# Four convolution pairs of a fused FFN kernel from TensorE to ScalarE and GpSimd

## The edit

From the third group on, pairs 4, 8, 10 and 14 no longer go through TensorE. ScalarE makes their middle tap and bias into an fp32 buffer, as for the nine others; GpSimd makes the two outer taps as four products (one for each side and block, 256 columns, fp16 in, fp32 out), adds the two sides (512 columns, fp32) and adds that to the buffer (512 columns, fp32). The SiLU reads the buffer. There are five such buffers instead of four, and two tap buffers for GpSimd. TensorE keeps pairs 0, 6 and 7.

```diff
--- before.py
+++ after.py
@@ -44,10 +44,12 @@
 
 V_STEPS = {1: (1, 2), 2: (1, 2), 3: (1, 1), 5: (1, 2), 9: (1, 2), 11: (1, 2),
            12: (2, 2), 13: (2, 2), 15: (1, 1)}
-NYV = 4
-T_PAIRS = [n for n in range(NP) if n not in V_PAIRS]
+P_PAIRS = [4, 8, 10, 14]
+NYV = 5
+Y_PAIRS = sorted(V_PAIRS + P_PAIRS)
+T_PAIRS = [n for n in range(NP) if n not in Y_PAIRS]
 FULL = 2
-DIAG = T_PAIRS + V_PAIRS
+DIAG = T_PAIRS + Y_PAIRS
 
 
 def pe_index(i, n):
@@ -69,8 +71,18 @@
     return len(V_PAIRS) * (i - FULL) + V_PAIRS.index(n)
 
 
-def v_pair(q):
-    return FULL + q // len(V_PAIRS), V_PAIRS[q % len(V_PAIRS)]
+def p_index(i, n):
+
+    return len(P_PAIRS) * (i - FULL) + P_PAIRS.index(n)
+
+
+def y_index(i, n):
+
+    return len(Y_PAIRS) * (i - FULL) + Y_PAIRS.index(n)
+
+
+def y_pair(q):
+    return FULL + q // len(Y_PAIRS), Y_PAIRS[q % len(Y_PAIRS)]
 
 
 def on_pe(i, n):
@@ -155,6 +167,9 @@
     yv_at = diag_at + len(T_PAIRS) * 6 * 128 * 2
     yv = [at("yv%d" % i, [128, 2, GT], F32, yv_at + 8 * GT * i)
           for i in range(NYV)]
+    tap = [at("tap%d" % i, [128, 2, GT], F32, yv_at + 8 * GT * (NYV + i))
+           for i in range(2)]
+    assert yv_at + 8 * GT * (NYV + 2) <= diag_at + 8192 * 3
     w2q_at = top
     w2q = sbuf("w2q", [128, HC, D], F8)
     q_at = top
@@ -219,7 +234,7 @@
     psCD = [ps["C"], ps["D"]]
     psE, psF, psG, psH = ps["E"], ps["F"], ps["G"], ps["H"]
 
-    names = ["yc", "yd", "yw", "const", "xl", "xr", "st",
+    names = ["yc", "yd", "yw", "tp", "tsum", "pd", "const", "xl", "xr", "st",
              "vs", "cst", "sum1", "ab1", "w1m", "w1q", "w2m", "w2q", "bn", "xq",
              "dgs", "hev", "amd", "dgr", "qm", "hq", "qf", "att", "su", "sx",
              "fin", "acc",
@@ -393,11 +408,11 @@
                 return
             j = DIAG.index(n)
             q = pe_index(i, n)
-            if n == 0:
+            if n == (0 if i < FULL else T_PAIRS[0]):
                 t.wait_ge(S["rh"], i + 1)
                 if i == 2:
                     t.wait_ge(S["re2"], 1)
-            if n % 2 == 0:
+            if n % 2 == 0 or not on_pe(i, n - 1):
                 t.wait_ge(S["lh"], 8 * i + n // 2 + 1)
             if i == 0:
                 t.wait_ge(S["dg"], n + 1)
@@ -716,9 +731,10 @@
 
             q = v_index(i, n)
             c = 2 * n + cc
-            y = yv[q % NYV][:, cc, :]
+            yq = y_index(i, n)
+            y = yv[yq % NYV][:, cc, :]
             if cc == 0:
-                v.wait_ge(S["yc"], q + 1)
+                v.wait_ge(S["yc"], yq + 1)
                 v.wait_ge(S["rh"], min(i + 1, NG))
                 if i == 2:
                     v.wait_ge(S["re2"], 1)
@@ -880,7 +896,8 @@
                         state(e, 0)
                 for back in (2, 1):
                     u = k0 - back
-                    if 0 <= u < 16 * NG and not on_pe(u // 16, u % 16):
+                    if (0 <= u < 16 * NG and not on_pe(u // 16, u % 16)
+                            and u % 16 in V_PAIRS):
                         for cc in range(2):
                             if V_STEPS[u % 16][cc] == back:
                                 conv_v(u // 16, u % 16, cc)
@@ -981,8 +998,11 @@
             if n == 0:
                 s.wait_ge(S["rh"], min(i + 2, NG))
             if not on_pe(i, n):
-                q = v_index(i, n)
-                s.wait_ge(S["yd"], q + 1)
+                q = y_index(i, n)
+                if n in P_PAIRS:
+                    s.wait_ge(S["pd"], p_index(i, n) + 1)
+                else:
+                    s.wait_ge(S["yd"], v_index(i, n) + 1)
                 s.activation(out=ring[i % 3][:, 2 * n:2 * n + 2, 2:GT + 2],
                              in_=yv[q % NYV][:, :, :],
                              func=AF.Silu).then_inc(S["sil"], 1)
@@ -998,14 +1018,14 @@
 
         def center(i, n):
 
-            q = v_index(i, n)
+            q = y_index(i, n)
             s.wait_ge(S["hev"], 16 * i + n + 1)
             if q < NYV:
 
-                over = V_PAIRS[(8 * GT * (q + 1) - 1) // 1536]
+                over = Y_PAIRS[(8 * GT * (q + 1) - 1) // 1536]
                 s.wait_ge(S["pcv"], pe_index(FULL - 1, over) + 1)
             else:
-                pi, pn = v_pair(q - NYV)
+                pi, pn = y_pair(q - NYV)
                 s.wait_ge(S["sil"], 16 * pi + pn + 1)
             for cc in range(2):
                 c = 2 * n + cc
@@ -1178,6 +1198,40 @@
                 gp.tensor_copy(out=ring[i % 3][:, cs, 1],
                                in_=ring[(i + 1) % 3][:, cs, GT + 1]).then_inc(S["lh"], 1)
 
+        def conv_p(i, n):
+
+            q = p_index(i, n)
+            if q == 0:
+
+                over = Y_PAIRS[(8 * GT * (NYV + 2) - 1) // 1536]
+                gp.wait_ge(S["pcv"], pe_index(FULL - 1, over) + 1)
+            else:
+                gp.wait_ge(S["pd"], q)
+            gp.wait_ge(S["yc"], y_index(i, n) + 1)
+            gp.wait_ge(S["rh"], min(i + 1, NG))
+            if i == 2:
+                gp.wait_ge(S["re2"], 1)
+            gp.wait_ge(S["lh"], 8 * i + n // 2 + 1)
+            for side in range(2):
+                for cc in range(2):
+                    c = 2 * n + cc
+                    o = 1 + 2 * side
+                    inst = gp.tensor_scalar(
+                        out=tap[side][:, cc, :],
+                        in0=ring[i % 3][:, c, o:o + GT],
+                        scalar1=convw[:, 3 * c + 2 * side:3 * c + 2 * side + 1],
+                        scalar2=None, op0=ALU.mult)
+            inst.then_inc(S["tp"], 1)
+            gp.wait_ge(S["tp"], q + 1)
+            gp.tensor_tensor(out=tap[0][:, :, :], in0=tap[0][:, :, :],
+                             in1=tap[1][:, :, :],
+                             op=ALU.add).then_inc(S["tsum"], 1)
+            gp.wait_ge(S["tsum"], q + 1)
+            y = yv[y_index(i, n) % NYV]
+            gp.tensor_tensor(out=y[:, :, :], in0=y[:, :, :],
+                             in1=tap[0][:, :, :],
+                             op=ALU.add).then_inc(S["pd"], 1)
+
         for p in phases:
             if p == -1:
                 gp.wait_ge(S["cst"], 2)
@@ -1198,6 +1252,9 @@
                             op=ALU.mult).then_inc(S["dg"], 1)
                 if 1 <= p <= NG and m % 2 == 1:
                     left_edge(p - 1, m // 2)
+                u = 16 * (p - 1) + m - 1
+                if (16 * FULL <= u < 16 * NG and u % 16 in P_PAIRS):
+                    conv_p(u // 16, u % 16)
                 if m == 7 and 0 <= p + 2 < NG:
                     newton(p + 2)
                 if p == 2 and m == 8:
```

## What the kernel has to compute

```python
xn = layernorm(x)                                  # x: 16 x 2048 x 1024, fp32
s = attention_with_decay(xn)                       # low-rank, small beside the rest
h = bit_linear(xn, w1)                             # 1024 -> 4096, int8 rows x ternary weights
h = depthwise_conv1d(h, conv_w, conv_b)            # 3 taps along the sequence, per channel
h = silu(h)
g = silu(bit_linear(h, w2))                        # 4096 -> 1024
return x + s * g
```

## Baseline

| | before |
|---|---|
| time, median of 3 | 1209.31 us (1209.09 to 1209.67) |
| profiled execution's own time | 1209.13 us |
| its span on the slowest core | 1207.6 us |
| TensorE busy | 1077.6 us (89%) |
| VectorE busy | 968.1 us (80%) |
| ScalarE busy | 763.8 us (63%) |
| GpSimd busy | 152.6 us (13%) |
| chain that ended last | PE 77%, DVE 7%, DMA 4%, issue 4%, POOL 4%, ACT 2% |
| centre tap on ScalarE, one block | 589 ns |
| SiLU of a pair from SBUF / of one block from PSUM | 630 ns / 470 to 472 ns |
| VectorE's outer tap, one block | 478 to 484 ns |
| VectorE's eviction of a pair from PSUM | 686 ns |

### One profiled run, no edit

One profiled execution on the slowest core, in us unless ns is written; L12 is line 12 of the kernel. 1 busy time (PEld: TensorE's weight loads), 2 busy tenths in 40 slices (PEclk: granted clock), 3 DMA queues, 4 the chain that ended last, 5 costly groups with the idle time before them and its releaser, 6 DMA issues.

```text
span 1207.6 us, 24472 instructions; the slowest of 8 cores (1202.7 to 1207.6 us)
## 1 busy us (share of the span) xinstructions
PE 1077.6 (89%) x7878; PEld 753.3 (62%) x7910; DVE 968.1 (80%) x1714; ACT 763.8 (63%) x1251; POOL 152.6 (13%) x389
## 2 busy tenths in 40 slices
PE   1147677899999999999999999999999999999887
PEld 1035466676776777777676767777677676766333
DVE  3768667848889898989888888989898988878873
ACT  4456788666767667675757675767666675636630
POOL 0003820201102020202010110102020200000000
PEclk9998899899999999999999999999999999999999
DMA  8965826211211112121102121211212110011111
GB/s 281 337 226 198 277 101 214 88 36 36 71 36 50 58 36 71 36 71 36 51 21 71 36 71 36 71 36 36 71 36 71 36 36 25 12 36 49 57 65 58
DMA packets 20028, 97.90 MB, mean 81 GB/s; under 512 B 1984, under 2 KB 1984, under 8 KB 14400
## 3 DMA queue, kind: packets, MB, share of 16 engines
q1 hardware_dynamic: 19904, 96.35, 23.4%
HBM read 79.56 MB, written 16.78 MB: 80 GB/s over the span
## 4 chain that ended last, share of the span: by engine, by line
PE 77%; DVE 7%; DMA 4%; issue 4%; POOL 4%; ACT 2%; SPq 1%; DVEq 0%; POOLq 0%; ACTq 0%
PE psE L424 17%; PE psF L424 17%; PE psA L385 16%; PE psB L385 16%; PE psD L410 3%; PE psC L410 3%; DMA sb_raw<-w1r 3%; POOL sb_diag L1193 2%; DMA sb_raw<-w2r 1%; PE psG L471 1%; SPq L287 1%; PE psG L361 1%; PE psH L361 1%; DVE sb_h L775 1%; DVE sb_bst L612 1%
## 5 line engine op out<-in xcount | busy, mean ns | idle before, releaser
L424 PE MATMUL psE<-sb_w2q,sb_h 128*128 128x512 fp8e4 x1024 | 388.0, 379 | 12.3 <-ACT sb_g L1049 6.6
L424 PE MATMUL psF<-sb_w2q,sb_h 128*128 128x512 fp8e4 x1024 | 388.1, 379 | 0.0
L385 PE MATMUL psA<-sb_xqT,sb_w1q 128*128 128x256 bf16 x2048 | 251.9, 278 | 8.0 <-DVE sb_h L709 6.1
L385 PE MATMUL psB<-sb_xqT,sb_w1q 128*128 128x256 bf16 x2048 | 246.2, 274 | 11.6 <-DVE sb_h L709 11.6
L385 PEld LDWEIGHTS psA<-sb_xqT,sb_w1q 128*128 128x128 fp8e4 x2048 | 203.4, 100 | 59.0 <-issue 9.4
L385 PEld LDWEIGHTS psB<-sb_xqT,sb_w1q 128*128 128x128 fp8e4 x2048 | 200.4, 98 | 60.2 <-issue 13.6
L424 PEld LDWEIGHTS psE<-sb_w2q,sb_h 128*128 128x128 f16 x1024 | 100.1, 98 | 114.2 <-issue 17.6
L775 DVE TENSOR_TENSOR sb_h<-sb_h,sb_rb 128x1024 int16<-128x1024 f16 x128 | 156.3, 1221 | 8.5 <-ACT sb_rb L908 3.3
L424 PEld LDWEIGHTS psF<-sb_w2q,sb_h 128*128 128x128 f16 x1024 | 100.1, 98 | 96.8
L730 DVE SCALAR_TENSOR_TENSOR sb_yv<-sb_h,sb_small,sb_yv 128x256 f32<-128x256 f16 x252 | 122.0, 484 | 27.7 <-DVE sb_yv L726 1.8
L908 ACT ACTIVATE sb_yv<-sb_h,sb_small 128x256 f32<-128x256 f16 x252 | 136.1, 589 | 0.0
(11 more groups left out here) (137 smaller groups left out, 1234.3 us busy)
## 6 DMA issues: line engine op xcount, KB each, us to landing
sb_raw<-w2r SPq DMA_DIRECT2D x26, 1024.0 KB, 6.4
sb_xin<-x SPq DMA_DIRECT2D x16, 1024.0 KB, 5.3
sb_raw<-w1r SPq DMA_DIRECT2D x16, 1024.0 KB, 24.4
sb_xres<-x SPq DMA_DIRECT2D x32, 512.0 KB, 4.1
out<-sb_g SPq DMA_DIRECT2D x32, 512.0 KB, 2.9
sb_wide<-wide SPq DMA_DIRECT2D x1, 1536.0 KB, 14.5
sb_small<-small SPq DMA_DIRECT2D x1, 385.5 KB, 15.7
```

The source lines that it names most:

```text
L385: mm = t.matmul(out=psAB[m % 2][:, cc * 256:(cc + 1) * 256], lhsT=w1q[:, 2 * m + cc, dk, :], rhs=xqT[p % 2][:, dk, :], start=(dk == 0), st ...
L424: mm = t.matmul(out=bank[:, 0:512], lhsT=ring[i % 3][:, c, 2 + tl * 128: 130 + tl * 128], rhs=w2q[:, c, o:o + 512], start=(c == 0), stop=( ...
```

## Measured

The edit cost 3.7% of the run time.

| | before | after |
|---|---|---|
| time, median | 1209.49 us (1209.09 to 1210.22) | 1253.7 us (1253.34 to 1254.65) |
| ratio | | 1.0366 (95% interval 1.0348 to 1.0384) |
| TensorE busy | 1077.6 us | 1059.4 us |
| VectorE busy | 968.1 us | 1064.7 us |
| ScalarE busy | 763.8 us | 806.7 us |

The change makes the kernel slower by 44 us.

The account below looks back on a forecast made before the run. TensorE set the pace at about 63 us a group; its relief alone would give 1173 us, but VectorE, slowed by GpSimd, was to take 64.5 to 65, near 2 us more times 14, about +26 us: 1235 us, range 1185 to 1280.

Parts of the forecast that it names:

- TensorE is the limit before; taking four pairs off it saves 36 us: Groups three to thirteen: TensorE busy 62.9 of 63 us; four pairs fewer save 2.6 us a group, 36 us in all.
- ScalarE has room: ScalarE's extra passes for the four pairs: 0.9 us a pair, 3.5 us a group on 41.8, which fits.
- GpSimd needs 4 us a pair: GpSimd's six instructions: 0.5 us each product, 1.0 us each sum, 4 us a pair, 16 to 17 us a group.
- The two engines shut each other out for whole instructions: VectorE and GpSimd: about 38 of VectorE's 55 us a group are two-SBUF-input instructions or fast copies, open to whole-instruction blocking.
- Some 0.7 of GpSimd's time comes on top of VectorE's: 12 us a group: VectorE beside GpSimd: 0.7 of GpSimd's 17 us added, 12 us, so 66 to 67 us a group by contention alone.
- The pace: 64.5 to 65 us a group, 26 us in all: Whole group, less what hides in VectorE's idle time and PSUM reads: near 2 us more, times 14, about +26 us.
- The strongest way to the other side: Blocking hits few instructions, VectorE gains under 5 us a group, TensorE stays the limit, near 1176 us; faster overall had 0.27.
- Late SiLUs and left edges behind GpSimd's queue: GpSimd's queue also delays the left edges and the SiLUs behind it; no size given.

## Afterwards

### Why the time grew, and what of the prediction held

**Main cause.** GpSimd's products and sums read SBUF, and a VectorE instruction with two SBUF inputs, or a cast to fp16, that starts while one of them runs mostly stands still until it ends: of 101 such instances of the first tap 83 got longer. VectorE's busy time went from 968 to 1065 us for the same 1714 instructions. It had been idle for about 8 us a group, some 4 of them waiting for TensorE, and now sets the pace, at 66.0 us a group where TensorE had set 62.7. The proof is a kernel with the four pairs still on TensorE and the same GpSimd work on private data that nobody waits for: 1252.8 us, against 1253.7 us for the change and 1209.5 us before. With the four pairs off TensorE and GpSimd reduced to one column the kernel took 1184.0 us. With fills in place of the arithmetic, which keep GpSimd busy for 5.8 us a pair (7.5 in the changed kernel) without reading, it took 1190.9 us, in a single execution.

**TensorE is the limit before; taking four pairs off it saves 36 us.** The limit was right. The relief is worth 26 us, not 36, when GpSimd works on one column (1184.0 us): 61.0 us a group from the first to the last tap (853.7 us for 14 groups), where 62.7 less 2.6 is 60.1. TensorE's busy time fell by 32.4 us there (1077.6 to 1045.2); what keeps the rest was not tried and stays open. Beside GpSimd's reading work the relief is worth nothing measurable: with private work that nobody waits for, the kernel took 1255.5 us with the relief and 1252.8 us without.

**ScalarE has room.** Right: 763.8 to 806.7 us busy, 3.1 us a group where 3.5 were reckoned (the 41.8 us to which they were added is 41.90 in the row shown).

**GpSimd needs 4 us a pair.** This term missed, by nearly half. It was scaled from the diag build, an instruction with broadcast inputs and an fp16 result. The product of 256 columns takes 0.92 us at the least, not 0.5, and 1.21 us on average; a sum of 512 columns 1.26 us at the least, not 1.0, and 1.42 and 1.29 us on average. A pair takes 7.5 us (420.0 us for 56 pairs), a group 30 us, not 17. These are the lines of GpSimd in the changed kernel (shortest/median/longest):

```profile
L1219 POOL TENSOR_SCALAR sb_tap<-sb_h,sb_small x224: 916/1142/2909, 289.3 to 1192.0; 128x256 f32<-128x256 f16 x112
...
L1231 POOL TENSOR_TENSOR sb_yv<-sb_yv,sb_tap x56: 1259/1265/2064, 294.6 to 1194.5; 128x512 f32<-128x512 f32 x56
```

The Trainium skill (GPSIMD Engine Reference, section 3.1) has about 2.6 cycles for each element of a two-input operation at 1.2 GHz, which gives an estimate of 1.1 us for the 512 elements of a sum. The traces agree: a sum of 512 columns took 1.26 us at the least, and with GpSimd's work cut to one column of each block a sum of two columns took 0.20 us, which leaves 1.06 us for the other 510.

**The two engines shut each other out for whole instructions.** Right, and read from few lines of the trace before: a 1.23 us clamp that took 2.30 us beside GpSimd's building of the diagonal matrices, and two-element GpSimd instructions of 0.2 us that took up to 1.28 us. The kind of instruction was right too: the ones with two SBUF inputs and the fast cast got longer, the reduction and the PSUM evictions did not. "Shut out" holds for an instance that meets one of the other engine already running; 149 of the 252 first taps met no GpSimd instruction longer than 0.8 us.

**Some 0.7 of GpSimd's time comes on top of VectorE's: 12 us a group.** This share missed. It was (1064.7 - 968.1) / 14 = 6.9 us a group, 0.23 of GpSimd's 30 us. The wait is split between the two engines (GpSimd's product is on average 0.30 us longer than its shortest), and it falls on only those instances that meet: the median tap went from 477 to 479 ns, the longest from 487 to 1498 ns. The too small price and the too large share partly cancelled, and that was luck.

**The pace: 64.5 to 65 us a group, 26 us in all.** It is 66.0 us, and 44 us in all. The step that was mis-sized is the idle time into which VectorE's growth could fall. 54.7 us of VectorE's work in 63 became 60.6 in 65, and VectorE still had some 4.4 us a stretch in which it did nothing: short gaps between its own instructions, which the kernel before has as well. Of the 8 us of idle time before, only the waits for TensorE could be filled, 52.3 us in 800 or about 4 us a group; growth of 6.9 less 4 gives 2.9, and 3.3 were measured. That 54.7 and 12, the 66 to 67 us that contention alone was to give, come near the 66.0 us is luck again: 5 us too many for the share stand in for 4.4 us of gaps that were left out. 1253.7 us lies within 1185 to 1280.

**The strongest way to the other side: VectorE gains under 5 us a group, TensorE stays the limit, near 1176 us.** It did not come about, as VectorE gained 6.9. The threshold was too high as well: with GpSimd's reading work for two of the four pairs VectorE gained 3.0 us a group over the one-column kernel (1010.1 against 967.7 us busy), and the kernel took 1202.3 us, not 1184.0. With TensorE relieved, VectorE waits for it for only 28.5 us in 800, about 2 us a group, and growth beyond that costs time.

**Late SiLUs and left edges behind GpSimd's queue.** They were named and given no price, and no reason for that. Alone, with GpSimd's hand-over set as late as in the changed kernel and its work cut to one column, they cost 33 us over the 1184.0 us: 1216.6 us. So the schedule would have lost the gain even without the held instructions. In the changed kernel they add nothing on top, since VectorE is behind anyway: the kernel in which nobody waits for GpSimd's products and sums took 1255.5 us. Two costs that each hold up the same pipeline did not add up.

### What to carry to other kernels

Before work goes to GpSimd, list VectorE's instructions in that stage that have two SBUF inputs or are fast casts, and compare what GpSimd would add to them with the time in which VectorE waits there for the engine at the limit; its short gaps between its own instructions don't count, as they stay. Here each microsecond of reading GpSimd work added 0.23 us to VectorE, and the first half of the work cost 18 us, the second 53 us. Relieving TensorE also shrinks VectorE's waits for it (from 52.3 to 28.5 us in 800), so the same GpSimd work costs more beside it: 43 us with the four pairs left on TensorE (1209.9 to 1252.8 us), 71 us with them off it (1184.0 to 1255.5 us). And the price of a GpSimd instruction is to be taken from one of the same operation and types.

### What the runs showed of the hardware that was not expected

A GpSimd fill and a GpSimd sum are different neighbours for VectorE. Beside fills of 968 ns the two-input tap stays at 478 ns with 489 at most, while the cast to fp16, 0.42 us at the median, takes up to 1.23 us; beside products and sums both are held. And a GpSimd product of one fp16 input is not cheaper than a sum of two fp32 inputs per column: 0.92 us at the least for 256 columns against 1.26 us for 512. Nor is it once the time of the smallest instruction is taken off (0.28 us for a product of one column, 0.20 us for a sum of two): 2.5 ns a column against 2.1.
